# Local attention layers: the output projection and its residual addition once per pair of tiles

## The chip, the cores and the metric

The kernel runs on the 8 cores of one Trainium2 chip. Each core has one sequence of the batch of 8 and runs the same program on it; nothing is exchanged between cores. The metric is the time on the device of the slowest core, in microseconds (us), the median over runs.

A core has five engines that run side by side, each through its own queue in order: TensorE (PE; its weight loads are listed apart as PEld), VectorE (DVE), ScalarE (ACT), GpSimd (POOL) and SyncE (SP), which here only issues transfers. They are ordered among each other by semaphores that are waited for and incremented by hand-written code.

## What is computed

A network of four stages on x of shape (8, 512, 128). The last, by far the longest, is a stack of six layers, each a local attention with 16 heads of 64 and a window of 32 tokens, and a gated feed-forward. Cut to what matters here (everything is f32):

```python
def attn_layer(x, Wqkv, qs, ksc, Wo):
    q, k, v = jnp.split(x @ Wqkv, 3, -1)          # 16 heads of 64: INNER = 1024
    q, k = l2norm(q) * qs, l2norm(k) * ksc        # then rotated by position
    out = local_attention(q, k, v)                # scores to the own window of 32 and the one before
    return out.transpose(0, 2, 1, 3).reshape(b, n, INNER) @ Wo     # 1024 -> 128

def ffn_layer(x, g, bln, W1, b1, W2, b2):
    hg = layer_norm(x, g, bln) @ W1 + b1          # 128 -> 2 x 341
    a, gate = jnp.split(hg, 2, -1)
    return a * jax.nn.gelu(gate, approximate=False) @ W2 + b2

for i in range(6):
    x = attn_layer(shift_tokens(x), ...) + x
    x = ffn_layer(shift_tokens(x), ...) + x
```

`shift_tokens` moves the upper 64 of the 128 channels by one token. The change concerns `out @ Wo` and the `+ x` behind it.

## The kernel before

The stream x lies with its 128 channels on the partitions and the 512 tokens along the free dimension. `LocalLayers.run` goes through the six layers as a pipeline over `TILES` = 24 tiles of 128 tokens (four a layer), two of them a pair: `PAIRS` = 12. The feed-forward works on a whole pair (256 columns), the attention on one tile at a time.

The order of work on each engine is written out by hand. `TENSOR_SLOT`, `SCALAR_SLOT`, `VECTOR_SLOT`, `POOL_SLOT` and `SYNC_SLOT` list the steps of one slot: a name, a stage, and what the step works on. Slot k runs every step with pair k - stage, so a full slot has one pair being projected to queries, keys and values (stage 0 on TensorE), the pair before it in its weighing and output projection (stage 1), and the feed-forward of that one or of the pair before (stages 1 and 2). `steps_of` walks through the list; nothing is reordered at run time. Slots in which all stages have a pair are called full here. For steps named in `TILE_STEPS`, the first number behind the stage is the tile within the pair, and the last number of a TensorE step is the PSUM bank it writes: one of four (`la_banks`, 512 f32 a partition) or one of two wide ones. `bank_uses` counts the uses of each bank from the same list, and a step waits until the use before it was moved out of the bank (`moved[j]`).

The steps around the change, in the order of the data:

- `turn_weights` (L1564, PE): transposes the attention weights `la_pn`, once GpSimd has divided them by their sums (`normalize`, L1739; it waits for VectorE's `totals`, L1938 and L1940, which wait for ScalarE's `exps`, L1811).
- `take_weights` (L1830, ACT), `weigh` (L1585, PE), `take_weighed` (L1838, ACT): the weighted values of tile n go to `la_os[:, n % 2]`. `take_weighed` waits until the projection two tiles back has read that half.
- `out` (L1598, PE): the output projection of one tile, eight matmuls of 128 columns that sum up in a bank. It waits for both halves of `la_os` of its tile.
- `add_x` (L1947, DVE): adds the stream and writes `xb`, as two operations, since the upper 64 partitions lie one token further. It increments the bank's `moved`.
- `ff_center` (L1609, PE) takes the mean from the 256 columns of the pair, behind both tiles' `add_x`; then come `ff_square` (L1844, ACT), `ff_mean` (L1615, PE), `ff_rstd` (L1851, L1853, ACT), `ff_norm` (L1954, L1958, DVE), `ff_up` (L1622, L1623, PE), `gelus`, `ff_gate`, `ff_down` (L1632, PE) and `ff_add`.
- `project` and `values` (L1525, L1533, PE) make the queries, keys and values; `scale` (L1725, POOL) writes `la_qkn`, which `turn` (L1542, PE) transposes, first the queries' two halves and then the keys'; `take_q` and `take_k` (L1785, L1796, ACT) copy them out, and `score` (L1556, PE) makes the scores.

A matmul of f32 operands leaves two records on PE in the trace, a transpose one.

Of the kernel before, what the change touches and what calls it, by code (L numbers as in the profile page):

```python
# [17 lines left out]
P = 128  # L18
# [1339 lines left out]
class LocalLayers:  # L1358
# [75 lines left out]
    def run(self, A, result):  # L1434
# [12 lines left out]
        with ExitStack() as ctx:  # L1447
# [42 lines left out]
            with nc.Block() as block:  # L1490
                @block.tensor
                def _(pe):
# [96 lines left out]
                    def out(n, _):  # L1589
                        to = bank("out", n)  # L1590
                        if n % TT == 0:
                            pe.wait_ge(me.weights_f[layer_of(n) % 2], me.LOADS_F * (layer_of(n) // 2 + 1))
                        for u in range(2):
                            j, count = place[("weigh", n, u)]

                            pe.wait_ge(moved[j], count)
                        for p in range(NPAIR):
                            mm = pe.matmul(to[:, 0:P], me.wo[:, layer_of(n) % 2, p, :], os_[:, n % 2, p, :], start=(p == 0),  # L1598
                                           stop=(p == NPAIR - 1))
                        mm.then_inc(sem["out_done"], 1)  # L1600

                    def ff_center(b, _):
                        to = bank("ff_center", b)
                        j, count = place[("out", 2 * b + 1)]

                        pe.wait_ge(moved[j], count)
                        j, count = place[("out", 2 * b)]
# [149 lines left out]
                def _(act):  # L1757
# [75 lines left out]
                    def take_weighed(n, u):  # L1833
                        j, _ = place[("weigh", n, u)]
                        act.wait_ge(sem["weighed"], 2 * n + u + 1)
                        if n >= 2:
                            act.wait_ge(sem["out_done"], n - 1)
# [45 lines left out]
                def _(dve):  # L1883
# [58 lines left out]
                    def add_x(n):  # L1942
                        j, _ = place[("out", n)]
                        dve.wait_ge(sem["out_done"], n + 1)
                        at = P * (n % TT)
                        for (r, to), (_, x) in zip(in_place(S.xb, at, P), in_place(xs(n // TT), at, P)):
                            ins = dve.tensor_tensor(to, mid[r, j, 0:P], x, ALU.add)  # L1947
# [60 lines left out]
TILE_STEPS = ("project values turn score turn_weights weigh out lay rotate rotate_last scale normalize squares inverse_norms "  # L2008
              "take_q take_k take_v exps take_weights take_weighed sums rope mask center totals add_x").split()
# [5 lines left out]
    ("turn_weights", 1, 1, 0, 0, 1), ("project", 0, 1, 0, 0), ("turn_weights", 1, 1, 0, 1, 2), ("out", 1, 0, 0),  # L2015
    ("turn_weights", 1, 1, 1, 0, 3), ("turn_weights", 1, 1, 1, 1, 2), ("weigh", 1, 1, 0, 1), ("turn", 0, 0, 0, 0, 3),
    ("project", 0, 1, 1, 1), ("weigh", 1, 1, 1, 0), ("turn", 0, 0, 0, 1, 1), ("turn", 0, 0, 1, 0, 3),
    ("turn", 0, 0, 1, 1, 2), ("out", 1, 1, 0), ("score", 0, 0, 0, 2), ("ff_center", 1, 0), ("score", 0, 0, 1, 3),
# [115 lines left out]
```

## Time and profile before

| | us |
|---|---|
| median of the three runs (719.9 to 781.23) | 725.69 |
| the profiled execution's own time | 717.17 |
| its span on the slowest core (core 2) | 715.2 |
| spans of the eight cores | 708.3 to 715.2 |

The time of a run is somewhat longer than the span, which goes from a core's first to its last instruction. All rows below are of core 2. The earlier stages take about the first 260 us; the pipeline over the pairs runs from there to about 695, and the end of the last feed-forward and the output follow.

In a row of a timeline the first number is the start in us from the span's start and the second the time until the last of the merged instructions ends. Matmuls are pipelined: records of one line start closer together than each takes. "[0.35 <-ACT la_kt L1796]" at a row's end is idle time of the engine ahead of it and what ended it.

### The profile page before, as it was taken

What the parts mean: (1) busy time and instruction counts of PE and PEld (TensorE: products, weight loads), DVE (VectorE), ACT (ScalarE), POOL (GpSimd) and SP (SyncE); (2) the same over time, 40 slices, a digit from 0 to 9 for tenths busy, and PEclk for the clock granted to TensorE, in tenths of its full rate; (3) what the DMA queues carried; (4) which work ended last, traced back from release to release, by engine and by line L of the source; (5) the groups of instructions that cost most, each with busy time, mean ns of one, the idle gap of its engine ahead of it and who ended that gap; (6) DMA issues with size and microseconds to landing.
All of it is one profiled execution on the core that took longest, in us unless ns stands there. A gap on an engine that the chain in (4) does not pass through costs nothing.

```text
span 715.2 us, 14623 instructions; the slowest of 8 cores (708.3 to 715.2 us)
## 1 busy us (share of the span) xinstructions
PE 630.7 (88%) x5619; PEld 415.8 (58%) x5622; DVE 482.5 (67%) x841; ACT 464.8 (65%) x823; POOL 348.9 (49%) x233
## 2 busy tenths in 40 slices
PE   4458998699979756999999999999999999999984
PEld 3202222344439625777777777777777777777772
DVE  2656751431056587879797979797979797979733
ACT  3003666454452227888888888888888888888862
POOL 2200000002101259858685878587858785868630
PEclk8655899899999989999999999999999999999998
DMA  4440005374000000104010601070107010401010
GB/s 121 86 108 8 1 2 171 101 214 152 0 0 2 0 1 10 37 1 137 3 45 2 196 3 46 1 196 2 46 2 196 2 46 1 105 1 46 1 46 15
DMA packets 31301, 38.52 MB, mean 54 GB/s; under 512 B 12699, under 2 KB 23713, under 8 KB 30321
## 3 DMA queue, kind: packets, MB, share of 16 engines
q1 hardware_dynamic: 29577, 35.12, 17.6%
q10 hardware_dynamic: 792, 1.84, 1.1%
q0 software_dynamic: 864, 0.63, 0.7%
q8 instruction: 45, 0.74, 0.4%
q14 instruction: 23, 0.19, 0.1%
HBM read 27.35 MB, written 1.05 MB: 40 GB/s over the span
## 4 chain that ended last, share of the span: by engine, by line
PE 45%; ACT 8%; issue 7%; POOL 4%; DVE 1%; ACTq 0%; DVEq 0%; POOLq 0%
PE la_wide_banks L1525 11%; PE la_banks L1585 7%; PE la_banks L1556 7%; PE la_banks L1598 6%; PE la_banks L1564 6%; PE la_banks L1542 5%; ACT la_qb L1785 2%; ACT L1856 2%; ACT la_ff_gate L1864 1%; PE la_banks L1615 1%; PE la_banks L1609 1%; POOL la_qkn L1725 1%; ACT la_kt L1796 1%; POOL la_t L1715 1%; ACT la_pn L1811 1%
## 5 line engine op out<-in xcount | busy, mean ns | idle before, releaser
L1525 PE MATMUL la_wide_banks<-la_wqkv,xa 128*128 128x512 f32 x192 | 92.0, 603 | 7.7 <-POOL la_vn L1752 5.8
L1733 POOL TENSOR_TENSOR la_pr<-la_pr,la_max 128x512 f32<-128x512 f32 x48 | 61.0, 1270 | 74.3 <-DVE la_max L1933 74.3
L1715 POOL TENSOR_TENSOR la_t<-la_t 128x1024 f32<-128x1024 f32 x36 | 85.2, 2367 | 23.6 <-DVE la_t L1911 23.4
L1725 POOL TENSOR_TENSOR la_qkn<-la_t,la_rn 128x1024 f32<-128x1024 f32 x48 | 91.9, 1914 | 2.0
L1739 POOL TENSOR_TENSOR la_pn<-la_pn,la_rsum 128x768 f32<-128x768 f32 x48 | 70.6, 1472 | 18.0 <-DVE la_rsum L1940 16.5
L1830 ACT ACTIVATE la_pt<-la_banks 96x512 f32<-96x512 f32 (+1 forms) x96 | 53.1, 592 | 17.0 <-PE la_banks L1564 17.0
L1811 ACT ACTIVATE la_pn<-la_pr 64x512 f32<-64x512 f32 x96 | 60.2, 628 | 4.6 <-POOL la_pr L1733 3.5
L1906 DVE TENSOR_TENSOR la_t<-la_wide_banks,la_cs 128x1024 f32<-128x1024 f32 x48 | 58.1, 1210 | 5.4 <-ACT la_sq L1763 5.1
L1911 DVE TENSOR_TENSOR la_t<-la_wide_banks,la_cs 128x512 f32<-128x512 f32 x96 | 61.3, 680 | 0.0
L1938 DVE TENSOR_REDUCE la_sum<-la_pn 128x8 f32<-128x768 f32 x48 | 45.6, 950 | 22.4 <-ACT la_pn L1811 21.6
L1888 DVE TENSOR_REDUCE la_ss_floored<-la_sq 128x16 f32<-128x1024 f32 x48 | 58.3, 1214 | 0.7
L1556 PE MATMUL la_banks<-la_kt,la_qb 128*64 128x64 f32 x1536 | 52.5, 224 | 7.0 <-ACT la_kt L1796 6.2
L1556 PEld LDWEIGHTS la_banks<-la_kt,la_qb 128*64 128x64 f32 x1536 | 48.3, 138 | 17.0 <-ACT la_kt L1796 13.3
L1564 PE MATMUL la_banks<-square,la_pn 128*96 128x128 f32 (+1 forms) x384 | 55.2, 277 | 3.2 <-POOL la_pn L1739 2.3
L625 DVE TENSOR_REDUCE a_max<-a_ring 128x1 f32<-128x512 f32 x64 | 40.3, 684 | 26.1 <-PE a_ring L487 26.1
L1785 ACT ACTIVATE la_qb<-la_banks 64x512 f32<-64x512 f32 x96 | 56.6, 589 | 1.9 <-PE la_banks L1542 1.0
L877 POOL MEMSET rt_parts<- 128x384 f32 x1 | 0.4, 418 | 117.2 <-POOLq L702 117.2
L1564 PEld LDWEIGHTS la_banks<-square,la_pn 128*96 128x96 f32 (+1 forms) x384 | 43.1, 135 | 23.0 <-issue 17.7
L1763 ACT ACTIVATE la_sq<-la_wide_banks 128x1024 f32<-128x1024 f32 x48 | 49.2, 1024 | 9.5 <-PE la_wide_banks L1525 8.8
L1542 PE MATMUL la_banks<-square,la_qkn 128*128 128x128 f32 x384 | 51.3, 276 | 4.3 <-POOL la_qkn L1725 4.3
L1525 PEld LDWEIGHTS la_wide_banks<-la_wqkv,xa 128*128 128x128 f32 x192 | 33.4, 194 | 33.4 <-issue 24.4
L1542 PEld LDWEIGHTS la_banks<-square,la_qkn 128*128 128x128 f32 x384 | 42.9, 140 | 15.2 <-issue 7.5
(265 smaller groups left out, 1243.6 us busy)
## 6 DMA issues: line engine op xcount, KB each, us to landing
la_wqkv<-in_L_ffn_Wqkv SPq DMA_DIRECT2D x6, 1536.0 KB, 8.1
la_vp<-la_vn SPq DMA_DIRECT2D x24, 256.0 KB, 3.3
la_wo<-in_L_ffn_Wo SPq DMA_DIRECT2D x6, 512.0 KB
la_vp<-la_vn SPq DMA_DIRECT2D x24, 128.0 KB, 2.4
moe_w<-in_L_ffn_w SPq DMA_DIRECT2D x1, 2048.0 KB, 12.1
la_w<-in_L_ffn_W SPq DMA_DIRECT2D x6, 341.0 KB
a_stacked<-a_scratch ACTq DMA_DIRECT2D x3, 288.0 KB
a_stacked<-a_scratch SPq DMA_DIRECT2D x3, 288.0 KB
```

Of the source, the lines that this page charges most:

```text
L1525: mm = pe.matmul(to[:, half, :], x, me.wqkv[:, w, at:at + BANK], start=True, stop=True)
L1542: tr = pe.transpose(to[:, P * j:P * j + P], qkn[:, m, at:at + P], S.ident[:, :])
L1556: mm = pe.matmul(to[r:r + HALF, HALF * p:HALF * p + HALF], qb[:, n % 2, p, w, :], kt[:, p, at:at + 2 * WIN], start=True, stop=True, skip_g ...
L1564: tr = pe.transpose(to[0:keys, P * j:P * j + P], pn[:, (2 * n + u) % 4, NPAIR // 2 * v + j, 0:keys], S.ident[:, :])
L1715: pool.tensor_tensor(t1[:, m, :], t1[:, m, :], t2[:, m, :], ALU.add).then_inc(sem["rotated"], 1)
L1725: pool.tensor_tensor(qkn[:, m, :].rearrange("p (h d) -> p h d", h=H2), t1[:, m, :].rearrange("p (h d) -> p h d", h=H2), rn[:, m, :].unsque ...
L1733: pool.tensor_tensor(pr[:, u, :, :], pr[:, u, :, :], mx[:, i, :].unsqueeze(2).broadcast_to([P, NPAIR, 2 * WIN]), ALU.subtract).then_inc(se ...
L1739: pool.tensor_tensor(pn[:, i, :, keys], pn[:, i, :, keys], rs[:, i, :].unsqueeze(2).broadcast_to([P, NPAIR, 3 * WIN]), ALU.mult).then_inc( ...
L1785: ins = act.activation(qb[r, n % 2, 4 * g:4 * g + 4, :, WIN * half:WIN * half + WIN], mid[r, j, :].rearrange("p (a w t) -> p a w t", a=4, ...
L1811: ins = act.activation(pn[r, i, :, at:at + 2 * WIN], pr[r, u, :, :], ACT.Exp, scale=QK_SCALE)
L1888: dve.tensor_reduce(floored[:, m, :, 0], sq[:, m, :].rearrange("p (h d) -> p h d", h=H2), AX_X, ALU.add).then_inc(sem["raw_sums"], 1)
L1911: ins = dve.tensor_tensor(to2[:, :, to], raw[:, :, other], cs[:, w, 1, i, m, to].unsqueeze(1).broadcast_to([P, H2, hd]), ALU.mult)
```

## The change

The step `out` takes a pair b in place of a tile n: eight matmuls of 256 columns, with both tiles' `la_os` as one moving operand, where there were two times eight of 128. It waits for all four `weigh` copies. In the slot it stands where the second tile's stood; the place of the first tile's is gone. `add_x` becomes one step a pair too, of two 64x256 additions, in the place of the second tile's. `ff_center` waits for one `add_x`, and `take_weighed` for the projection of the pair before (`n // 2` in place of `n - 1`). Bank 0 is used once less a slot. The other lists, ScalarE's, GpSimd's and SyncE's, are unchanged.

```diff
-                    def out(n, _):
-                        to = bank("out", n)
-                        if n % TT == 0:
-                            pe.wait_ge(me.weights_f[layer_of(n) % 2], me.LOADS_F * (layer_of(n) // 2 + 1))
-                        for u in range(2):
-                            j, count = place[("weigh", n, u)]
-
-                            pe.wait_ge(moved[j], count)
+                    def out(b, _):
+                        to, w = bank("out", b), b // 2 % 2
+                        if b % 2 == 0:
+                            pe.wait_ge(me.weights_f[w], me.LOADS_F * (b // 4 + 1))
+                        for n in (2 * b, 2 * b + 1):
+                            for u in range(2):
+                                j, count = place[("weigh", n, u)]
+
+                                pe.wait_ge(moved[j], count)
                         for p in range(NPAIR):
-                            mm = pe.matmul(to[:, 0:P], me.wo[:, layer_of(n) % 2, p, :], os_[:, n % 2, p, :], start=(p == 0),
+                            mm = pe.matmul(to[:, 0:PAIR], me.wo[:, w, p, :], os_[:, :, p, :], start=(p == 0),
                                            stop=(p == NPAIR - 1))
                         mm.then_inc(sem["out_done"], 1)
...
-                        j, count = place[("out", 2 * b + 1)]
-
-                        pe.wait_ge(moved[j], count)
-                        j, count = place[("out", 2 * b)]
+                        j, count = place[("out", b)]
+
                         pe.wait_ge(moved[j], count)
...
                         if n >= 2:
-                            act.wait_ge(sem["out_done"], n - 1)
+                            act.wait_ge(sem["out_done"], n // 2)
...
-                    def add_x(n):
-                        j, _ = place[("out", n)]
-                        dve.wait_ge(sem["out_done"], n + 1)
-                        at = P * (n % TT)
-                        for (r, to), (_, x) in zip(in_place(S.xb, at, P), in_place(xs(n // TT), at, P)):
-                            ins = dve.tensor_tensor(to, mid[r, j, 0:P], x, ALU.add)
+                    def add_x(b):
+                        j, _ = place[("out", b)]
+                        dve.wait_ge(sem["out_done"], b + 1)
+                        at = PAIR * (b % 2)
+                        for (r, to), (_, x) in zip(in_place(S.xb, at, PAIR), in_place(xs(b // 2), at, PAIR)):
+                            ins = dve.tensor_tensor(to, mid[r, j, 0:PAIR], x, ALU.add)
                         ins.then_inc(moved[j], 1)
...
-    ("turn_weights", 1, 1, 0, 0, 1), ("project", 0, 1, 0, 0), ("turn_weights", 1, 1, 0, 1, 2), ("out", 1, 0, 0),
+    ("turn_weights", 1, 1, 0, 0, 1), ("project", 0, 1, 0, 0), ("turn_weights", 1, 1, 0, 1, 2),
...
-    ("turn", 0, 0, 1, 1, 2), ("out", 1, 1, 0), ("score", 0, 0, 0, 2), ("ff_center", 1, 0), ("score", 0, 0, 1, 3),
+    ("turn", 0, 0, 1, 1, 2), ("out", 1, 0), ("score", 0, 0, 0, 2), ("ff_center", 1, 0), ("score", 0, 0, 1, 3),
```

On TensorE, the second half of a full slot, from the last short transposes of the weights to the scores. Before:

```order
L1564 MATMUL la_banks<-square,la_pn 96x128 x4
L1598 MATMUL la_banks<-la_os,la_wo 128x128 x8
L1564 MATMUL la_banks<-square,la_pn 128x128 x8
L1585 MATMUL la_banks<-la_pt,la_vp 64x64 x16
L1542 MATMUL la_banks<-square,la_qkn 128x128 x4
L1525 MATMUL la_wide_banks<-la_wqkv,xa 128x512 x2
L1585 MATMUL la_banks<-la_pt,la_vn 64x64 x16
L1542 MATMUL la_banks<-square,la_qkn 128x128 x12
L1598 MATMUL la_banks<-la_os,la_wo 128x128 x8
L1556 MATMUL la_banks<-la_kt,la_qb 64x64 x16
L1609 MATMUL la_banks<-xb,square 128x256
```

The same place with the change:

```order
L1564 MATMUL la_banks<-square,la_pn 96x128 x4
L1564 MATMUL la_banks<-square,la_pn 128x128 x8
L1585 MATMUL la_banks<-la_pt,la_vp 64x64 x16
L1542 MATMUL la_banks<-square,la_qkn 128x128 x4
L1525 MATMUL la_wide_banks<-la_wqkv,xa 128x512 x2
L1585 MATMUL la_banks<-la_pt,la_vn 64x64 x16
L1542 MATMUL la_banks<-square,la_qkn 128x128 x12
L1599 MATMUL la_banks<-la_os,la_wo 128x256 x8
L1556 MATMUL la_banks<-la_kt,la_qb 64x64 x16
L1608 MATMUL la_banks<-xb,square 128x256
```

The long transposes (L1564 128x128) now follow the short ones directly, and one projection of 256 columns stands ahead of the scores.

On VectorE, from the reduction of a tile's squares to the feed-forward's normalization, one slot to the next. Before:

```order
L1947 TENSOR_TENSOR xb<-la_banks,xa 64x128 x2
L1888 TENSOR_REDUCE la_ss_floored<-la_sq 128x16
L1893 TENSOR_REDUCE la_ss<-la_ss_floored 128x16
L1906 TENSOR_TENSOR la_t<-la_wide_banks,la_cs 128x1024
L1911 TENSOR_TENSOR la_t<-la_wide_banks,la_cs 128x16x32 x2
L1906 TENSOR_TENSOR la_t<-la_wide_banks,la_cs 128x1024
L1911 TENSOR_TENSOR la_t<-la_wide_banks,la_cs 128x16x32 x2
L1947 TENSOR_TENSOR xb<-la_banks,xa 64x128 x2
L1888 TENSOR_REDUCE la_ss_floored<-la_sq 128x16
L1893 TENSOR_REDUCE la_ss<-la_ss_floored 128x16
L1929 TENSOR_TENSOR la_pr<-la_banks,la_mask 128x512
L1933 TENSOR_REDUCE la_max<-la_pr 128x8
```

With the change:

```order
L1887 TENSOR_REDUCE la_ss_floored<-la_sq 128x16
L1892 TENSOR_REDUCE la_ss<-la_ss_floored 128x16
L1905 TENSOR_TENSOR la_t<-la_wide_banks,la_cs 128x1024
L1910 TENSOR_TENSOR la_t<-la_wide_banks,la_cs 128x16x32 x2
L1905 TENSOR_TENSOR la_t<-la_wide_banks,la_cs 128x1024
L1910 TENSOR_TENSOR la_t<-la_wide_banks,la_cs 128x16x32 x2
L1946 TENSOR_TENSOR xb<-la_banks,xa 64x256 x2
L1887 TENSOR_REDUCE la_ss_floored<-la_sq 128x16
L1892 TENSOR_REDUCE la_ss<-la_ss_floored 128x16
L1928 TENSOR_TENSOR la_pr<-la_banks,la_mask 128x512
L1932 TENSOR_REDUCE la_max<-la_pr 128x8
```

The first pair of additions is gone, and the second is twice as wide, with the same work behind it. Lines from L1599 on are one lower in the changed file than before.

## Rows read from the trace of the kernel before

**Rows 1.** the page's busy time by engine: us, share of the span, number of instructions.

```profile
PE 630.7 (88%) x5619; PEld 415.8 (58%) x5622; DVE 482.5 (67%) x841; ACT 464.8 (65%) x823; POOL 348.9 (49%) x233
```

**Rows 2.** windows: us; busy us (records) of five engines; granted clock, DMA share, GB/s.

```profile
265.00:300.00 35.00, 28.62 (x334) 20.62 (x335) 28.69 (x44) 25.82 (x47) 31.03 (x20) 1.00 0.10 24
480.00:516.00 36.00, 35.58 (x399) 26.56 (x398) 30.15 (x49) 30.55 (x54) 28.12 (x19) 1.00 0.12 33
696.00:715.00 19.00, 9.60 (x37) 6.28 (x35) 5.76 (x13) 4.75 (x9) 0.00 (x0) 0.82 0.05 14
```

**Rows 3.** timeline of PE, core 2: start us, us, engine, line, operation, out<-in, records.

```profile
483.59 1.95 PE L1598 MATMUL la_banks<-la_os,la_wo 128*128 128x128 f32 x16
...
505.14 1.04 PE L1564 MATMUL la_banks<-square,la_pn 128*128 128x128 f32 x8
...
510.32 0.60 PE L1564 MATMUL la_banks<-square,la_pn 128*96 128x128 f32 x4
510.90 2.02 PE L1598 MATMUL la_banks<-la_os,la_wo 128*128 128x128 f32 x16
512.76 1.04 PE L1564 MATMUL la_banks<-square,la_pn 128*128 128x128 f32 x8
...
518.69 0.82 PE L1542 MATMUL la_banks<-square,la_qkn 128*128 128x128 f32 x6
...
519.56 1.95 PE L1598 MATMUL la_banks<-la_os,la_wo 128*128 128x128 f32 x16
521.59 1.15 PE L1556 MATMUL la_banks<-la_kt,la_qb 128*64 128x64 f32 x32
522.67 0.70 PE L1609 MATMUL la_banks<-xb,square 128*128 128x256 f32 x2
...
523.30 0.28 PE L1556 MATMUL la_banks<-la_kt,la_qb 128*64 128x64 f32 x2
```

**Rows 4.** the same timeline, feed-forward and the scores behind it.

```profile
527.51 0.59 PE L1622 MATMUL la_banks<-la_ff_h,la_w 128*128 128x256 f32 x2
527.94 0.59 PE L1623 MATMUL la_banks<-la_ff_h,la_w 128*128 128x256 f32 x2
...
534.75 1.47 PE L1556 MATMUL la_banks<-la_kt,la_qb 128*64 128x64 f32 x43 [0.35 <-ACT la_kt L1796]
```

**Rows 5.** timeline of POOL at the same places.

```profile
510.38 1.47 POOL L1739 TENSOR_TENSOR la_pn<-la_pn,la_rsum 128x768 f32<-128x768 f32 x1 [0.60 <-DVE la_rsum L1940]
...
516.11 1.91 POOL L1725 TENSOR_TENSOR la_qkn<-la_t,la_rn 128x1024 f32<-128x1024 f32 x1
```

**Rows 6.** timeline of ACT.

```profile
507.80 1.27 ACT L1811 ACTIVATE la_pn<-la_pr 64x512 f32<-64x512 f32 x2
...
518.67 0.59 ACT L1838 ACTIVATE la_os<-la_banks 128x512 f32<-128x512 f32 x1
```

**Rows 7.** timeline of DVE.

```profile
521.55 0.59 DVE L1947 TENSOR_TENSOR xb<-la_banks,xa 64x128 f32<-64x128 f32 x2 [0.33 <-PE la_banks L1598]
...
526.63 0.68 DVE L1958 TENSOR_SCALAR la_ff_h<-la_ff_work,la_ln 128x256 f32<-128x256 f32 x1
```

**Rows 8.** instructions by line: records, ns min/median/max, first and last start.

```profile
L1598 PE MATMUL la_banks<-la_os,la_wo x384: 275/275/348, 295.0 to 696.9; 128*128 128x128 f32 x192
...
L1954 DVE TENSOR_TENSOR la_ff_work<-la_banks,la_ff_work x10: 415/416/418, 346.3 to 670.1; 128x256 f32<-128x256 f32 x10
...
L1974 DVE SCALAR_TENSOR_TENSOR xa<-la_banks,la_b,xb x20: 475/485/494, 354.6 to 678.8; 64x256 f32<-64x256 f32 x20
```

**Rows 9.** timeline of the last slot, PE and POOL.

```profile
682.44 1.47 POOL L1739 TENSOR_TENSOR la_pn<-la_pn,la_rsum 128x768 f32<-128x768 f32 x1
...
684.05 1.70 PE L1564 MATMUL la_banks<-square,la_pn 128*128 128x128 f32 x8 [1.25 <-POOL la_pn L1739]
...
688.98 1.47 POOL L1739 TENSOR_TENSOR la_pn<-la_pn,la_rsum 128x768 f32<-128x768 f32 x1 [2.52 <-DVE la_rsum L1940]
...
691.33 1.04 PE L1564 MATMUL la_banks<-square,la_pn 128*128 128x128 f32 x8
```

More of the change, by code:

```diff
@@ L2002, in _ @@
                         ins.then_inc(sem["stream_done"], 1)
-TILE_STEPS = ("project values turn score turn_weights weigh out lay rotate rotate_last scale normalize squares inverse_norms "
-              "take_q take_k take_v exps take_weights take_weighed sums rope mask center totals add_x").split()
+TILE_STEPS = ("project values turn score turn_weights weigh lay rotate rotate_last scale normalize squares inverse_norms "
+              "take_q take_k take_v exps take_weights take_weighed sums rope mask center totals").split()
 WIDE_USES = ("project", "values")
@@ L2032 @@
 VECTOR_SLOT = (
-    ("rope", 2, 1, 1), ("add_x", 3, 1), ("sums", 2, 1, 1), ("mask", 2, 0, 0), ("rotate_last", 2, 1), ("ff_norm", 3),
+    ("rope", 2, 1, 1), ("add_x", 3), ("sums", 2, 1, 1), ("mask", 2, 0, 0), ("rotate_last", 2, 1), ("ff_norm", 3),
     ("mask", 2, 0, 1), ("totals", 2, 0, 0), ("ff_gate", 3, 0), ("ff_gate", 3, 1), ("ff_gate", 3, 2), ("ff_add", 3),
     ("mask", 2, 1, 0), ("totals", 2, 0, 1), ("mask", 2, 1, 1), ("totals", 2, 1, 0), ("rope", 1, 0, 0), ("sums", 1, 0, 0),
-    ("totals", 2, 1, 1), ("rope", 1, 0, 1), ("sums", 1, 0, 1), ("add_x", 2, 0), ("sums", 1, 1, 0), ("rope", 1, 1, 0),
+    ("totals", 2, 1, 1), ("rope", 1, 0, 1), ("sums", 1, 0, 1), ("sums", 1, 1, 0), ("rope", 1, 1, 0),
 )
```

## The prediction, made before the changed kernel ran

> **What bounds the kernel now.** The page's busy shares come first [rows 1]: TensorE is busy for 88% of the span, VectorE 67%, ScalarE 65%, GpSimd 49%. The windows say where [rows 2]: in a 36 us stretch of the local layers TensorE is busy for 35.58 us at clock 1.00, the other three for 28 to 31. The PE timeline [rows 3] has the period: the projection of the second tile (L1598) starts at 483.59 and again at 519.56, 35.97 us later, and it is the same for all eleven full slots: the first projection of all is at 295.0 [rows 8], six such periods ahead of the one at 510.90. In a full slot one pair is in the middle of its attention, the next is being projected and the one before is in its feed-forward. A twelfth slot, without projections, and the end of the last feed-forward follow.
>
> So TensorE sets the pace, but what it waits for is nearly zero only because the order gives every producer just enough time. Work taken from it is worth something only if the operand of the next step is there sooner. I therefore read, for each step behind the removed one, when its producer ends.
>
> **What the matmuls cost by themselves.** Each f32 matmul leaves two records. The output projection of a tile is 16 records, 1.95 us with the last one's 0.275 us of pipeline, so one per (1.95 - 0.275) / 15 = 0.112 us [rows 3]. No 256-column projection is in this trace. The nearest rows are the feed-forward's 128x256 matmuls, also f32 and with new weights each time: 0.43 us for two records [rows 4], 0.2155 us each. A pair's projection now takes 32 records or 3.57 us, and then 16 or 3.45 us. That is a gain of 0.13 us a pair; bounds are no gain (16 records at twice 0.112 are 3.57) and 16 records at 0.112, 1.79 us, if the load of the weights alone set the pace. I take 0.2155, whose operands are of the same form.
>
> The Trainium skill ("TensorE: Matmul & The Clock Gate", section "Back-to-back issue gap") has sustained spacings of 81 ns at 128 columns and 131 ns at 512, so that wider matmuls become much cheaper per column. By an estimate from these two a 256-column one costs about 98 ns against 162 ns for two, and the projection of a pair would shrink from 3.57 to about 2.2 us, and the sum below would become -2 us. The trace's spacing of 0.2155 us at 256 columns does not agree with that, so I give it little.
>
> **Removing the first projection.** It starts at 510.90 and the weights' transposes behind it (L1564) at 512.76; the four transposes ahead of it start at 510.32, 0.109 us apart (the eight of 512.76 take 1.04 us, with the last one's 0.275), so without it L1564 could start at 510.76, 2.00 us sooner [rows 3]. But L1564 needs the weights that GpSimd normalizes, and that operation runs from 510.38 to 511.85 [rows 5]. It waits 0.60 us for VectorE's sum and reciprocal, which follow ScalarE's exponentials of 507.80 to 509.07 [rows 6]. These follow transposes that TensorE issues at 505.14, ahead of the removed step [rows 3], so they do not move. From the end of such an operation to the L1564 that waits for it I allow 0.14 us, as in the last slot (682.44 + 1.47 to 684.05 [rows 9]). L1564 then starts at 511.99: 0.77 us sooner, and 1.23 us of wait take the place of the work.
>
> A second point follows on the same engine. GpSimd goes on without a gap: scale of the next queries, a rotation, and scale of the next keys from 516.11 to 518.01, which shows no idle time ahead of it [rows 5]. The keys' transposes, eight of the twelve records of L1542, begin at 518.69 [rows 3] and can't start before 518.15. So at that point no more than 0.54 us of the lead is left, whatever was gained ahead. The weighed values that the projection also needs are taken by ScalarE at 518.67 to 519.26 [rows 6], behind work that moves forward with TensorE by 0.5 us or more, so they are there.
>
> **The wide projection.** It starts at 519.56 - 0.54 = 519.02. Its last record starts 15 x 0.2155 = 3.23 us later, at 522.25. It takes 0.38 us itself (0.59 for two records, less one spacing [rows 4]) and ends at 522.63, and score matmuls (L1556) start 0.07 us before such an end, as they do behind L1609 (522.67 + 0.70 against 523.30): at 522.56. In the old order they start at 521.59 [rows 3], 0.15 us later than that rule gives. Result: they start 0.97 us later in the slot than before.
>
> **The addition.** The trace has two adds of 64x128 for 0.59 us behind the projection [rows 7], four a pair, 1.18 us. The wide form, 64x256, isn't in it; bounds are the 128x256 add from PSUM, 416 ns, and the 64x256 three-operand form, 485 ns [rows 8]. I take 416, as it is the same operation: 0.83 us a pair, 0.35 us less work in all, but 0.25 us more behind the projection. It starts 0.04 us after the last record's end at 522.63 (521.51 to 521.55 before), at 522.67, and ends at 523.50, 1.36 us later than before (522.14). The centering (L1609) comes at 523.64 behind the score matmuls anyway, so the addition stays hidden behind them, with 0.04 us to spare after the semaphore; at 485 ns it would show with 0.1 us.
>
> Queued behind it on VectorE without a gap are the sums of the keys' squares, a mask, a rotation and the feed-forward's normalization, ending at 527.31; L1622 starts at 527.51 [rows 4, 7]. That has 0.06 us to spare and is 1.36 late where TensorE is 0.97 late, so L1622 waits a further 0.3 us. I count this at nothing: further down, L1556 at 534.75 waits 0.35 us for ScalarE's key copies [rows 4], which run in one piece from the feed-forward's variance and so are 0.97 late, and that wait shrinks by the same 0.3. If this cover were gone, 0.3 us a slot would be added. The POOL and SP queues are passed by nothing, no DMA is moved, and the removed early addition (again 0.59 us) only brings forward reductions of VectorE that TensorE does not wait for next.
>
> **Sum.** 11 slots x 0.97 = 10.7 us. In the twelfth slot the same GpSimd operation ends at 690.45 and L1564 starts at 691.33 [rows 9], so (with the 0.14) 0.74 us are gained; the projection there stands behind a wait, and for a pair it is 1.66 us longer to the end of its last record (3.23, the 0.07 that the first spacing is longer after a wait, and 0.38, against the 2.02 of a tile behind a wait [rows 3]), and here nothing hides the addition's 0.25: together +1.2 us. In all +11.9 us on the profiled execution's 717.17 (its span is 715.2), which is 729.1 us. The runs shown are 725.69 in the median and 719.9 at the lowest, so the profiled one lies low; the mean of these two and the profiled one is 3.7 us above it. I put the same on the sum: **733 us**, 1.6% more than the kernel before.
>
> **Rivals.**
> 1. *The freed time is real.* If GpSimd's spans, which the page calls rough, end sooner than they show, or another cover takes over, all 2.00 us come back and the wide projection costs 1.51 (3.54 from its start to the scores, against 2.03): 11 x -0.49 + 1.2 = -4.2 us, about 717 on the same basis. For it: TensorE is busy for 35.58 of 36 us. Against: where L1564 is seen waiting for la_pn, it starts 0.14 us after the end of GpSimd's span [rows 9], so that end is real. 0.10.
> 2. *The feed-forward's chain becomes the bound.* If the addition takes 485 ns, or the 0.3 us at L1622 is not given back at L1556, each slot grows by 1.3 to 1.4 us: +16 us, 737. This is the one that ends over 2% slower: it decides from 1.2 us a slot. For it: the margins are 0.04 and 0.06 us. Against: the wait that can absorb it stands in each slot. 0.24.
> 3. *Wide matmuls are limited by their weights' load.* At the lower bound of 1.79 us for a pair's projection in place of 3.45, every slot and the tail lose 1.66 us against my sum: 11 x -0.69 - 0.5 = -8 us, 713. For it: the 128-column records may well be paced by the load. Against: the feed-forward's records [rows 4], where each record has new weights and still takes 0.2155 us. 0.02. The skill's page on TensorE, section "Back-to-back issue gap", is this rival's rule.
> 4. *The clock.* The new wait of 1.2 us leaves TensorE less busy. The last stretch, with half its time idle, has a clock of 0.82 [rows 2]; a loss of 0.05 would cost 1.8 us in a slot of 36, 20 us in eleven, beside the 11.9 of the sum: 753. Against: the stretch from 265 on, with TensorE busy for 28.62 of 35 us, is at 1.00 [rows 2]. 0.06.
> 5. That only half of the stall shows (the transposes wait once, for less): +0.5 us a slot, +7 us, 728. 0.08.
>
> **How the numbers follow.** My forecast, 0.8 to 1.1 us a slot, has a chance of 0.50. About 2% is what a measurement of this kernel can tell from no change; 2% is 14 us, 2.5 above the sum. Faster by over 2% has 0.01. Slower by over 2% has rivals 2 and 4 and a small part of the forecast's upper edge: 0.32. The rest, 0.67, is within 2%. The range runs from 720 (rival 5 on the profiled execution's own low time, less 4 us for a share of rival 1) to 743 (rival 2 on the median of the runs shown); the forecast's own range is 728 to 738.
>
> **What would show it.** In the profile of the changed kernel: starts of L1599 36.9 us apart and not 35.5; an idle time of 1.2 us ahead of L1564, put down to GpSimd's la_pn, where there was none in a full slot; a short one ahead of L1542 after la_qkn; 16 records of L1599 in about 3.6 us; adds of 64x256 near 416 ns; L1621 waiting for la_ff_h; L1556 waiting less for la_kt. Wrong would be a period under 36.0 us, records of L1599 far from 0.2155 us, or a clock below 1.00 in the full slots.

## The result, and the profile after

The changed kernel takes 738.23 us (median of four runs, 733.76 to 739.17) where the kernel before takes 725.73: a ratio of 1.0203, 95% interval 1.0159 to 1.0246. In some runs the cores of one half of the chip have a lower clock than the others, whatever the kernel; the ratios leave such runs out and are therefore not the quotients of the medians (1.017 here). The kernel became slower; whether by more than 2%, the interval leaves open. The forecast was 733 us, a ratio of 1.010 to that median; the direction and the range hold, the growth is about half of what was measured. The profiled execution took 738.2 us, and its cores' spans lie further apart than before (721.0 to 736.2 us, against 708.3 to 715.2). What sets the cores apart comes last in the experiments; first the slot, on core 2 again.

The page's busy times, of its slowest core. TensorE still works for 636 us, the same as before within a percent, now 86% of a longer span [rows 1]:

```profile
PE 635.9 (86%) x5430; PEld 407.1 (55%) x5430; DVE 478.1 (65%) x817; ACT 466.1 (63%) x823; POOL 348.1 (47%) x233
```

The windows of core 2, with the columns of [rows 2]. A full slot has 35.5 us of TensorE in 37 us, at a clock of 1.00:

```profile
484.00:521.00 37.00, 35.51 (x384) 25.68 (x383) 29.70 (x47) 30.63 (x55) 27.97 (x19) 1.00 0.09 23
703.00:723.00 20.00, 10.38 (x34) 6.17 (x33) 6.03 (x13) 4.74 (x9) 0.00 (x0) 0.78 0.05 14
```

TensorE's timeline, to be held against [rows 3, 4]:

```profile
483.91 3.62 PE L1599 MATMUL la_banks<-la_os,la_wo 128*128 128x256 f32 x16
...
506.98 1.04 PE L1564 MATMUL la_banks<-square,la_pn 128*128 128x128 f32 x8
...
512.16 0.60 PE L1564 MATMUL la_banks<-square,la_pn 128*96 128x128 f32 x4
513.83 1.35 PE L1564 MATMUL la_banks<-square,la_pn 128*128 128x128 f32 x8 [1.07 <-POOL la_pn L1738]
...
519.58 1.53 PE L1542 MATMUL la_banks<-square,la_qkn 128*128 128x128 f32 x12
520.95 3.62 PE L1599 MATMUL la_banks<-la_os,la_wo 128*128 128x256 f32 x16
524.50 1.15 PE L1556 MATMUL la_banks<-la_kt,la_qb 128*64 128x64 f32 x32
525.61 0.67 PE L1608 MATMUL la_banks<-xb,square 128*128 128x256 f32 x2
...
530.74 0.67 PE L1621 MATMUL la_banks<-la_ff_h,la_w 128*128 128x256 f32 x2
...
537.66 2.09 PE L1556 MATMUL la_banks<-la_kt,la_qb 128*64 128x64 f32 x64 [0.20 <-ACT la_kt L1795]
```

The wide projection starts at 483.91 and again at 520.95: a period of **37.04 us**, against 35.97. The places line up if each is counted from the transposes that both kernels issue at the same place of the slot, 505.14 before and 506.98 now (1.84 later). The long transposes are at 513.83, or 511.99 on the old scale, exactly where the prediction put them, with the idle time ended by GpSimd. They then take 1.35 us in place of 1.04. The last transposes begin at 519.58 (517.74 against 518.20 before, 0.46 us sooner), and the scores at 524.50 (522.66 against 521.59, 1.07 us later). That is the whole growth of the period. Behind it L1621 starts a further 0.32 us late (530.74, or 528.90 against 527.51), which is given back by the scores at 537.66. About half of it comes back as a shorter wait ahead of them (0.20 us in place of 0.35), the rest from there to the end of the feed-forward's last product (6.71 us in place of 6.89). That product now, and in the kernel before:

```profile
535.99 1.46 PE L1631 MATMUL la_banks<-la_ff_hidden,la_w 128*128 128x256 f32 x6
...
532.84 1.56 PE L1632 MATMUL la_banks<-la_ff_hidden,la_w 128*128 128x256 f32 x6
```

GpSimd's row for the second tile's last weights and for the keys [rows 5]:

```profile
512.22 1.47 POOL L1738 TENSOR_TENSOR la_pn<-la_pn,la_rsum 128x768 f32<-128x768 f32 x1 [0.62 <-DVE la_rsum L1939]
...
517.94 1.90 POOL L1724 TENSOR_TENSOR la_qkn<-la_t,la_rn 128x1024 f32<-128x1024 f32 x1
```

The weights end at 513.69, 0.14 us ahead of the long transposes. ScalarE, from its timeline, has four copies in one piece here:

```profile
513.40 2.41 ACT L1829 ACTIVATE la_pt<-la_banks 96x512 f32<-96x512 f32 x4
```

The first two of the four (about 0.54 us each) empty the banks of the short transposes, the second of them bank 2 at 514.47; the second half of the long transposes, which writes to bank 2, starts 0.06 us later (514.53). The prediction did not look at that wait.

VectorE, the wide addition and the feed-forward's normalization [rows 7]; then the two new forms by line [rows 8]:

```profile
524.60 0.86 DVE L1946 TENSOR_TENSOR xb<-la_banks,xa 64x256 f32<-64x256 f32 x2 [2.15 <-PE la_banks L1599]
...
529.95 0.68 DVE L1957 TENSOR_SCALAR la_ff_h<-la_ff_work,la_ln 128x256 f32<-128x256 f32 x1
```

```profile
L1599 PE MATMUL la_banks<-la_os,la_wo x192: 379/379/454, 298.7 to 704.3; 128*128 128x256 f32 x192
...
L1946 DVE TENSOR_TENSOR xb<-la_banks,xa x24: 416/424/430, 302.4 to 705.2; 64x256 f32<-64x256 f32 x24
```

The projection's records: (3.62 - 0.38) / 15 = 0.216 us each. A wide addition takes 424 ns. The last slot of core 2 [rows 9]:

```profile
697.16 1.06 PE L1564 MATMUL la_banks<-square,la_pn 128*128 128x128 f32 x8 [1.60 <-POOL la_pn L1738]
...
701.03 3.69 PE L1599 MATMUL la_banks<-la_os,la_wo 128*128 128x256 f32 x16 [0.79 <-ACT la_os L1837]
```

From the first full slot's projection to the end, core 2 took 411.5 us before (303.7 to 715.2) and takes 424.4 now (298.7 to 723.1), 12.9 us more. That count starts at a step which itself comes sooner in its slot. Counted from the first matmul of the pipeline, which no part of the change precedes, core 2 took 460.9 us (254.34 to 715.2) and takes 473.4 (249.68 to 723.1): **12.6 us more**, where the sum had 11.9. Eleven slots at 1.07 are 11.8 of them.

### The profile page after: what moved, and what is told of

Read it like the earlier page. It is cut to its first block, busy times and chain, and to the rows that moved or that the text cites. A ratio compares the mean times of both kernels' runs of the same rounds, so it can differ in the third digit from the quotient of the medians.

```text
span 736.2 us, 14218 instructions; the slowest of 8 cores (721.0 to 736.2 us)
## 1 busy us (share of the span) xinstructions
PE 635.9 (86%) x5430; PEld 407.1 (55%) x5430; DVE 478.1 (65%) x817; ACT 466.1 (63%) x823; POOL 348.1 (47%) x233
## 3 DMA queue, kind: packets, MB, share of 16 engines
q10 hardware_dynamic: 792, 1.84, 1.2%
## 4 chain that ended last, share of the span: by engine, by line
PE 34%; ACT 15%; issue 10%; POOL 4%; DVE 1%; ACTq 0%; POOLq 0%; DVEq 0%
PE la_wide_banks L1525 8%; PE la_banks L1556 6%; PE la_banks L1599 6%; PE la_banks L1542 4%; ACT la_pn L1810 4%; PE la_banks L1585 4%; PE la_banks L1564 3%; ACT la_qb L1784 2%; ACT la_pt L1829 2%; ACT la_os L1837 2%; ACT la_sq L1762 1%; ACT la_ff_gate L1863 1%; PE la_banks L1608 1%; PE la_banks L1614 1%; POOL la_qkn L1724 1%
## 5 line engine op out<-in xcount | busy, mean ns | idle before, releaser
L1564 PE MATMUL la_banks<-square,la_pn 128*96 128x128 f32 (+1 forms) x384 | 57.5, 278 | 17.4 <-POOL la_pn L1738 15.7
L1564 PEld LDWEIGHTS la_banks<-square,la_pn 128*96 128x96 f32 (+1 forms) x384 | 41.8, 133 | 42.8 <-issue 33.8
L1556 PEld LDWEIGHTS la_banks<-la_kt,la_qb 128*64 128x64 f32 x1536 | 48.0, 138 | 16.5 <-ACT la_kt L1795 9.2
L1556 PE MATMUL la_banks<-la_kt,la_qb 128*64 128x64 f32 x1536 | 52.5, 224 | 4.7 <-ACT la_kt L1795 4.7
L1542 PE MATMUL la_banks<-square,la_qkn 128*128 128x128 f32 x384 | 51.8, 278 | 4.3 <-POOL la_qkn L1724 4.3
L487 PE MATMUL a_ring<-a_stacked 72*128 72x512 bf16 x64 | 32.0, 523 | 23.8 <-DMA a_stacked<-a_scratch 23.8
```

The costliest lines, as they stand in the source:

```text
L1542: tr = pe.transpose(to[:, P * j:P * j + P], qkn[:, m, at:at + P], S.ident[:, :])
L1556: mm = pe.matmul(to[r:r + HALF, HALF * p:HALF * p + HALF], qb[:, n % 2, p, w, :], kt[:, p, at:at + 2 * WIN], start=True, stop=True, skip_g ...
L1564: tr = pe.transpose(to[0:keys, P * j:P * j + P], pn[:, (2 * n + u) % 4, NPAIR // 2 * v + j, 0:keys], S.ident[:, :])
```

## The experiments

The experiments are read by the period of a slot at a clock of 1.00, since their whole times say little. `fill`, `order` and `bank0` took 755.20, 752.64 and 756.60 us on a chip where the kernel before took 737.98 and many cores of all kernels had a mean clock of about 0.90. `adds` took 739.04 us, once, on another chip where the kernel before took 722.29.

### Is the freed place a wait? The work put back (fill)

```diff
+                    def fill(b):
+                        j, count = place[("weigh", 2 * b, 1)]
+                        pe.wait_ge(moved[j], count)
+                        for p in range(NPAIR):
+                            pe.matmul(mid[:, j, 0:P], me.wo[:, b // 2 % 2, p, :], os_[:, 0, p, :], start=(p == 0),
+                                      stop=(p == NPAIR - 1))
...
-    ("turn_weights", 1, 1, 0, 0, 1), ("project", 0, 1, 0, 0), ("turn_weights", 1, 1, 0, 1, 2),
+    ("turn_weights", 1, 1, 0, 0, 1), ("project", 0, 1, 0, 0), ("turn_weights", 1, 1, 0, 1, 2), ("fill", 1),
```

> The eight 128-column matmuls of the first tile's projection are put back where they stood, between the two weight transposes, as work whose result nobody reads (they write bank 0, which the change has left free there); the wide projection stays. It adds 2.0 us of work to every full slot. Theory (the freed place is a wait): the wait for GpSimd of 1.23 us and the one for bank 2 of 0.34 us take it in, and only 2.0 - 1.6 = 0.4 to 0.5 us show: a period of 37.5 us. Rival (the freed time is real and something else lengthened the slot): the period grows by 2.0 us, to 39.0.

The period is 37.44 us: 2.0 us of matmuls cost 0.40. TensorE's timeline of this kernel, core 2 (L1607 is the work put back):

```profile
486.36 3.62 PE L1599 MATMUL la_banks<-la_os,la_wo 128*128 128x256 f32 x16
...
514.62 0.60 PE L1564 MATMUL la_banks<-square,la_pn 128*96 128x128 f32 x4
515.11 2.05 PE L1607 MATMUL la_banks<-la_os,la_wo 128*128 128x128 f32 x16
517.00 1.04 PE L1564 MATMUL la_banks<-square,la_pn 128*128 128x128 f32 x8
...
523.80 3.62 PE L1599 MATMUL la_banks<-la_os,la_wo 128*128 128x256 f32 x16
```

The long transposes follow at 517.00 with no wait ahead of them and take 1.04 us again. So 1.6 of the 2.0 us that the change took out of the slot are time in which TensorE has to wait anyway.

### The move without the widening (order)

```diff
-                        for p in range(NPAIR):
-                            mm = pe.matmul(to[:, 0:PAIR], me.wo[:, w, p, :], os_[:, :, p, :], start=(p == 0),
-                                           stop=(p == NPAIR - 1))
+                        for i in range(2):
+                            for p in range(NPAIR):
+                                mm = pe.matmul(to[:, P * i:P * i + P], me.wo[:, w, p, :], os_[:, i, p, :], start=(p == 0),
+                                               stop=(p == NPAIR - 1))
```

> The projection stays in the pair's place, but as two times eight matmuls of 128 columns into the two halves of the bank: the move without the widening. Theory (the move does nearly all, the widening gains 0.12 us): period 37.16 us, 0.12 more than the changed kernel's 37.04. Rival (the wide form itself is what costs, for instance by a slower read of the two tiles' strided operand): the period falls back towards 36 us. Should wide matmuls have been much cheaper per column, the period would rise by 1.3 us or more.

```profile
484.17 3.74 PE L1600 MATMUL la_banks<-la_os,la_wo 128*128 128x128 f32 x32
...
521.32 3.74 PE L1600 MATMUL la_banks<-la_os,la_wo 128*128 128x128 f32 x32
```

521.32 - 484.17 = 37.15 us (37.15 to 37.17 in the undisturbed slots of all cores). The widening is worth 0.11 to 0.12 us a slot; the move, with the addition once per pair, costs 1.18.

### The wait that the prediction left out (bank0)

```diff
-    ("turn_weights", 1, 1, 1, 0, 3), ("turn_weights", 1, 1, 1, 1, 2), ("weigh", 1, 1, 0, 1), ("turn", 0, 0, 0, 0, 3),
+    ("turn_weights", 1, 1, 1, 0, 3), ("turn_weights", 1, 1, 1, 1, 0), ("weigh", 1, 1, 0, 1), ("turn", 0, 0, 0, 0, 3),
```

> The second long transpose of the weights (second tile, second half, L1564) goes to bank 0, which the change left free, in place of bank 2. In the changed kernel it starts 0.69 us after the first one started, 0.26 of which is waiting for ScalarE to empty bank 2 (its copy ends 514.47, the transposes start 514.53), a wait that my prediction had left out. Theory: without it GpSimd's keys are the limit that I predicted, and the period is 36.96 us, 0.08 less than 37.04. Rival (something between there and the wide projection is the limit): still 37.04. If ScalarE was the only limit, 36.8.

TensorE's timeline of core 5, which had no loss of clock here:

```profile
487.46 3.62 PE L1599 MATMUL la_banks<-la_os,la_wo 128*128 128x256 f32 x16
...
517.39 1.07 PE L1564 MATMUL la_banks<-square,la_pn 128*128 128x128 f32 x8 [1.07 <-POOL la_pn L1738]
...
522.86 1.76 PE L1542 MATMUL la_banks<-square,la_qkn 128*128 128x128 f32 x12
524.45 3.62 PE L1599 MATMUL la_banks<-la_os,la_wo 128*128 128x256 f32 x16
```

The period is 36.99 us. The long transposes take 1.07 us, so the wait for bank 2 is gone, and the queries' and keys' transposes (L1542) now take 1.76 us where they took 1.53: GpSimd's keys have become the limit, as the prediction had it. Of 0.08 us expected, 0.05 came.

### Is the addition hidden? (adds)

```diff
-                        at = PAIR * (b % 2)
-                        for (r, to), (_, x) in zip(in_place(S.xb, at, PAIR), in_place(xs(b // 2), at, PAIR)):
-                            ins = dve.tensor_tensor(to, mid[r, j, 0:PAIR], x, ALU.add)
+                        for i in range(2):
+                            at = PAIR * (b % 2) + P * i
+                            for (r, to), (_, x) in zip(in_place(S.xb, at, P), in_place(xs(b // 2), at, P)):
+                                ins = dve.tensor_tensor(to, mid[r, j, P * i:P * i + P], x, ALU.add)
```

> The changed kernel with its addition as four operations of 64x128 in place of two of 64x256, behind the wide projection. They take 4 x 0.29 = 1.18 us against 0.86, 0.32 us more. In the changed kernel the centering (L1608) starts 0.15 us after the wide addition ends, so nothing hides it any longer. Theory (from here to the scores of the next slot everything hangs on the addition): the whole 0.32 us appears in the period, 37.36 us. Rival (the score matmuls still hide the addition, as my prediction had it with 0.04 us to spare): 37.04 to 37.1.

Both engines' timeline of core 2, the four additions and the centering behind them:

```profile
531.68 1.20 DVE L1947 TENSOR_TENSOR xb<-la_banks,xa 64x128 f32<-64x128 f32 x4 [2.15 <-PE la_banks L1599]
...
533.02 0.67 PE L1608 MATMUL la_banks<-xb,square 128*128 128x256 f32 x2 [0.30 <-DVE xb L1947]
```

The additions take 1.20 us in place of 0.86, TensorE waits for them, and the period is 37.38 us: all of the 0.34 us shows. The wide addition has no cover left. The centering starts 1.11 us after the scores in the changed kernel (524.50 to 525.61), 1.08 before the change (521.59 to 522.67) and 1.45 here (531.57 to 533.02).

### How much of it comes back (exps_bank0)

Beside bank 0, on ScalarE:

```diff
-    ("squares", 1, 0, 1), ("exps", 2, 1, 1), ("take_weighed", 2, 0, 0), ("inverse_norms", 1, 0, 0),
+    ("exps", 2, 1, 1), ("squares", 1, 0, 1), ("take_weighed", 2, 0, 0), ("inverse_norms", 1, 0, 0),
```

> Bank 0 for the second long transpose, as in the run before, and on ScalarE the exponentials of the second tile's second half (L1810) ahead of the squares (L1762) that stood before them. The wait of the long transposes for GpSimd goes back to these exponentials, which stand behind 1.03 us of squares. Theory: VectorE's sums and GpSimd's weights come 0.36 us sooner (then GpSimd's rotation ahead is the limit), GpSimd's keys too, ScalarE's copies for the weighing do not; a further 0.4 us of the freed time comes back: period 36.6 us against 36.99 with bank 0 alone, still 0.6 above the kernel before. Ratio to before about 1.01. Rival (the wait is not from that chain): 36.99 or more. That the time falls below the kernel before would need 35.9 us and is not expected.

Timelines of core 2, GpSimd's and TensorE's:

```profile
506.24 2.36 POOL L1714 TENSOR_TENSOR la_t<-la_t 128x1024 f32<-128x1024 f32 x1 [0.83 <-DVE la_t L1910]
508.75 1.47 POOL L1738 TENSOR_TENSOR la_pn<-la_pn,la_rsum 128x768 f32<-128x768 f32 x1
...
510.37 1.06 PE L1564 MATMUL la_banks<-square,la_pn 128*128 128x128 f32 x8 [0.61 <-POOL la_pn L1738]
...
517.43 3.62 PE L1599 MATMUL la_banks<-la_os,la_wo 128*128 128x256 f32 x16
```

517.43 - 480.90 (the start one slot earlier) is 36.53 us (36.5 to 36.6 in the undisturbed slots), 0.46 less than with bank 0 alone. TensorE waits 0.61 us for the weights in place of 1.07, and GpSimd makes them at 508.75 directly behind its rotation, with no wait for VectorE. So the wait does go back to the exponentials' place on ScalarE. It is still 0.56 us a slot above the kernel before: the bank and the reordering together take back half of the loss. By the rows the next limit is GpSimd's rotation ahead of the weights, which itself waits 0.83 us for VectorE; no run tests that. The expected ratio of about 1.01 did not come: the times were 738.88 and 739.01 us, against 722.29 for the kernel before. In the profile two of the eight cores had one slot of 41.8 or 42.9 us, the slowest core among them.

### The whole kernel again, and where the spread comes from (again, before_again, again2)

> The changed kernel once more, unaltered, timed beside the kernel before on one chip. In the two profiles core 2 takes 12.9 us more from its first full slot's projection to its end (424.4 against 411.5 us), and everything ahead of the pipeline over the pairs is the same code. If that is all that the change does, the ratio is 1 + 12.9/725.7 = 1.018, with a median near 738 where the kernel before has 725. If the change also slows the rest (a lower clock in the full slots, as rival 4 has it), the ratio is 1.025 or more and several cores show a clock of 0.5 inside full slots. Period of a full slot: 37.04 us.

On the chip of fill and order it gave 752.96 us against 737.98, a ratio of 1.0205. The interval of 0.9995 to 1.0414 is so wide that this pair alone does not tell the kernels apart. Taking only cores with a mean clock of at least 0.945 from all runs of this comparison, the changed kernel's span is 723.7 us on average (10 cores) and that of the kernel before 712.1 (18 cores): 11.6 us apart. The same from the first result and the runs beside adds: 725.0 (15) against 711.5 (21), 13.5 apart, though not timed side by side. The 12.6 us of core 2 lie between the two.

But the time is that of the slowest of eight, and single slots stand out on some cores.

> The kernel before, unaltered, for a second profile of its eight cores beside the changed one's on the same chip. In the profiles so far, single full slots of some cores of the changed kernel are 3 to 6 us longer than the rest, with the clock at half speed for a short while. Theory (such drops come with the chip, not with the change): here too some cores show a late first full slot (over 305 us) or single slots of 37 us or more, all others are 35.98. Rival (the wait that the change adds makes TensorE lose its clock in full slots): the kernel before has no slot over 37 us on any core, while the changed one has.

> The changed kernel's eight cores on the same chip as the run beside it. All undisturbed slots 37.04 us; theory: as many cores as in the run beside it (one or two of eight, give or take) have a disturbed slot, and the gap between two cores of the same clock is 13 us. Rival: clearly more disturbed slots than in the kernel before.

The kernel before again had no slot over 36.8 us on any core (728.18 us; slowest core of the profile 720.7); in its first profile three slots took 37.0 to 37.3 us. The changed one took 738.51 us, its slowest core 736.5, with full slots of 41.1 and 41.0 us on two cores. Over three profiles of the changed kernel, 4 of 24 cores have a stretch at half clock inside full slots; of the kernel before, 0 of 16. I had expected them to be equally frequent; that was wrong. The first profile of the changed kernel shows one of them. Its cores:

```profile
core 2: 723.1 us, clock 0.951
...
core 7: 736.2 us, clock 0.934
```

Most of the 13.1 us between these two cores is older than the change. The pipeline's first matmul, on core 2, on core 7, and on core 2 of the kernel before:

```profile
249.68 5.48 PE L1525 MATMUL la_wide_banks<-la_wqkv,xa 128*128 128x512 f32 x8 [5.80 <-POOL la_vn L1751]
...
259.40 5.36 PE L1525 MATMUL la_wide_banks<-la_wqkv,xa 128*128 128x512 f32 x8 [5.81 <-POOL la_vn L1751]
...
254.34 5.32 PE L1525 MATMUL la_wide_banks<-la_wqkv,xa 128*128 128x512 f32 x8 [5.81 <-POOL la_vn L1752]
```

Core 7 comes 9.7 us later out of the earlier stages, whose code is the same in both kernels, and only 3.5 us are its one long slot. The slowest core's 21.0 us over the kernel before (736.2 against 715.2) are thus, within rounding, 5.1 us of later start, the 12.6 us of the pipeline and 3.4 us of that one slot. Over the eight cores the pipeline starts between 246.8 and 254.3 us in the first profile of the kernel before, 248.2 and 257.9 in its second, and 248.0 and 259.4 here.

Core 7, TensorE's timeline and the windows of the same 9 us:

```profile
412.40 1.36 PE L1564 MATMUL la_banks<-square,la_pn 128*128 128x128 f32 x8 [1.07 <-POOL la_pn L1738]
415.51 1.26 PE L1585 MATMUL la_banks<-la_pt,la_vp 96*64 96x64 f32 x32 [1.76 <-issue]
...
411.00:413.00 2.00, 0.93 (x8) 0.50 (x5) 2.00 (x4) 2.00 (x4) 2.00 (x2) 1.00 0.08 23
413.00:416.00 3.00, 1.17 (x22) 0.94 (x22) 2.79 (x5) 1.24 (x3) 3.00 (x2) 1.00 1.04 325
416.00:420.00 4.00, 4.00 (x30) 2.50 (x26) 2.17 (x3) 2.50 (x7) 2.44 (x3) 0.57 0.65 257
```

Behind the new wait for GpSimd comes a second one, of 1.76 us, at the weighing. The step waits for the copy of the values into la_vp, a transfer that SyncE issues behind those of the next layer's feed-forward weights and just ahead of its attention weights; the 16 DMA engines are busy in these three us (1.04), and the copy came late. TensorE is busy for 0.93 of 2 and 1.17 of 3 us, and has a clock of 0.57 on average in the next four, so for most of them the lower of its two levels (0.50, 1.2 GHz). The slot took 40.51 us. The kernel before has that wait too, here on its core 1, without the other ahead of it, and kept its clock:

```profile
549.48 1.15 PE L1585 MATMUL la_banks<-la_pt,la_vp 96*64 96x64 f32 x32 [1.29 <-issue]
```

The two waits alone do not decide it, though. On core 1 of the same profile of the changed kernel the waits were 1.07 and 1.22 us and the clock stayed at 1.00; on core 7 of the run again2 they were 1.08 and 0.75 us and it fell to 0.50:

```profile
412.15 1.15 PE L1585 MATMUL la_banks<-la_pt,la_vp 96*64 96x64 f32 x32 [1.22 <-issue]
...
559.20 1.98 PE L1585 MATMUL la_banks<-la_pt,la_vp 96*64 96x64 f32 x32 [0.75 <-issue]
560.00:564.00 4.00, 4.00 (x30) 2.85 (x27) 2.76 (x5) 2.50 (x7) 2.73 (x2) 0.50 0.37 139
```

### The transfers moved (after_loads, before_loads)

```diff
+                        if n % TT == TT - 1:
+                            sp.wait_ge(laid[n % 2], LAYS * (n // 2 + 1))
                         l = layer_of(n) + 2
...
-                        if n % TT == TT // 2 and 2 <= l < DEPTH:
+                        if n % TT == TT - 1 and 2 <= l < DEPTH:
```

> In the changed kernel's profiles one or two of eight cores have a wait of 0.8 to 2.6 us at the weighing (L1585) in a slot with weight transfers, behind the new wait for GpSimd, and then 3 to 7 us at half the clock; the kernel before has such waits of up to 1.3 us on 4 of 16 cores and no loss of clock in full slots. Here SyncE issues both sets of the next weights behind the second tile's copy of the values (la_vp), once that copy has landed. Theory (the transfers delay that copy, and its wait together with the new one costs the clock): no wait at L1585 over 0.6 us and no half clock in full slots on any core, all slots 37.04 us, and the slowest core falls by some 5 us: ratio to before about 1.012 to 1.015, a median near 732 where the kernel before has 722. Rival (the losses are the chip's own): disturbed slots as before, ratio 1.02.

(Of the kernel before, 3 of 16 cores had such a wait of over 0.7 us; a fourth had one of 0.29.) No core of the profiled execution has a wait at L1585 or a slot other than 37.03 to 37.07 us, none has half the clock in a full slot, and the spans are closer together, the slowest and the fastest being:

```profile
core 0: 730.4 us, clock 0.945
...
core 5: 722.7 us, clock 0.951
```

What is left between these two is again older than the pipeline, which starts at 257.5 on core 0 and at 249.6 on core 5. The ratio is 1.0149, interval 1.0094 to 1.0205, and rests on 732.45, 731.88 and 730.98 us. That is not far from the slots alone (12.6 of 725.7 us, 1.017). The changed kernel's 1.0203, from other runs, is some 4 us more, which single long slots could be; but the two intervals overlap. One profile without a drop is weak evidence as well, where 20 of 24 cores had none either.

The other profiles help a little. With the place of the first projection empty and the transfers where they were, 9 of 56 cores have half the clock in a full slot (the changed kernel, order, bank0, adds, exps_bank0); with work in that place, 0 of 32 (the kernel before, with and without its transfers moved, and fill). So the link from the late copy and the new wait to the lost clock is likely; it is seen in single slots and not proven by the times.

> The same move of the transfers in the kernel before. Theory: its short waits at L1585 go, and with them up to 1.3 us in single slots of some cores; 0 to 3 us in the median, too little to tell from none by itself (ratio 0.996 to 1.0). It would then be the fastest of the four. Rival: the transfers now collide with something later and single slots get longer.

The same move in the kernel before gave 722.33 us against 722.32, a ratio of 0.9997 (0.997 to 1.0024): no difference. Its waits at L1585 are gone; in their stead L1598 waits for 1.11 us on one core and 0.56 us on another. No version beat the kernel before.

## Why the prediction was wrong in size

- **Removing the first projection.** Right: L1564 starts where it was put, and 1.23 us of wait stand where the work was. Fill shows the same from the other side.
- **"So at that point no more than 0.54 us of the lead is left, whatever was gained ahead."** The limit is real (bank0 reaches it, and only with bank 2 out of the way is L1542 held up by the keys as forecast), but another came first: bank 2, emptied by ScalarE only at 514.47. I had listed the waits for data and left out those for the bank to be written. The lead was 0.46 us.
- **The wide projection.** Right: 0.216 us a record, and 0.11 to 0.12 us a slot for the widening alone. The Trainium skill's much lower spacing for wide matmuls ("TensorE: Matmul & The Clock Gate", section "Back-to-back issue gap") does not show in these f32 rows. (The sum by it was also off: 1.25 us less for each of twelve projections makes -3 us, not -2.)
- **The addition.** 424 ns where 416 was taken. The Trainium skill ("VectorE: DVE Perf Modes", section "The TRN2 errata — SBUF-src ops pay a fixed extra latency per instruction") has (N + 151) / 0.96 ns for an f32 tensor_tensor add, checked there at N of 512 and 2048. An estimate by it at N = 256 is 424 ns, and the trace agrees. "With 0.04 us to spare" was not so: the centering starts 0.03 us later than the scores alone would let it, and adds shows that nothing more is covered.
- **The feed-forward.** Right that a further 0.3 us at L1621 is given back by the scores at L1556, but only 0.15 of it by the shorter wait there. Rival 2 did not happen.
- **"11 slots x 0.97 = 10.7 us."** The slot grew by 1.07 us, inside the forecast's 0.8 to 1.1: 0.08 more for bank 2 and 0.03 for the addition. A core grew by 12.6 us rather than 11.9, of which the rest beyond eleven slots is 0.8 where 1.2 was put.
- **"I put the same on the sum: 733 us."** This is the step that failed. Between 725.7, the median, and the profiled 717.17 I chose a base of 720.9, and the forecast became 7 us over the median where my own sum said 12. "1.6% more than the kernel before" is said of that base; of the median it is 1.0%. On the median the sum gives 737.6 us, and the measured 12.6 us of a core give 738.3, where 738.23 was measured. A difference read from a profile belongs on the median with which the result will be compared.
- **Rival 4, the clock, 0.06.** Undisturbed full slots run at 1.00, but my own sign of being wrong, a clock below 1.00 in a full slot, did appear: on 4 of 24 cores, core 7 of the first profile among them. Where the new wait meets a late copy, some cores lose 3 to 5 us in one slot, and the metric takes the slowest core. What that costs in the median stays open. The medians leave nothing for it (12.5 us measured, 12.6 from the slots), the two ratios leave some 4 us, and the median of the kernel before was itself 722 to 726 us in three sets of runs and 738 in a fourth.

## What to carry to other kernels

In a schedule written by hand an instruction can be free because it stands where its engine would wait: before taking it out, look up when each operand and each bank of the next steps is ready, and count only the lead that is left at the last such limit. Work that is merged to the later place is then paid in full there, together with what hangs on it. On eight cores read the slots of all and not only of one, and look first at when each core enters the part that was changed: much of the slowest core's lateness can be older.

## What the runs showed of the hardware

- On core 7, TensorE was busy for 2.10 of the 5.00 us with two waits (1.07 and 1.76 us), and its clock stood at 0.57 on average over the next four; with waits of 1.07 and 1.22 us it stayed at 1.00 on core 1, with 1.08 and 0.75 it fell to 0.50 on a core of again2. The wait of 1.07 us alone, in each slot of 37 us, left it at 1.00.
- The four narrow additions of a pair (64x128, from PSUM) take 1.20 us of VectorE and the two of twice the width 0.86: 0.34 us less. It is the larger of the two savings by width; TensorE's is 0.11 to 0.12 us a slot.
